# A macaron block with a recurrent time mix: x1 normalised on ScalarE, zero rows in the down weights, other instruction orders

## The edit

The normalised x1, which is the residual of the time mix, is computed by ScalarE and no longer by GpSimd. The last tile of the down weights gets zeros in the rows behind its 48 (multiplied by a column of ones and zeros), so the early products with it take 128 rows. In the last chunk of the last feed-forward the fifth hidden tile isn't split: two plain f32 products take its place. The lists of calls of all four compute engines are permuted, in the start, in the steady round and towards the end; the calls of the last chunk's last feed-forward keep their order.

```diff
@@ tensor
             def early_down(k, c):
...
-                rows = P if k < FULL else ILAST
...
-                      [(acc[c][:, t, :], hid1[0:rows, k % 2, ...], w_dr[0:rows, k, :])
+                      [(acc[c][:, t, :], hid1[:, k % 2, ...], w_dr[:, k, :])
...
             def down(s, c, it):
...
                 for p in range(IP):
+                    if (s, c, p) == (1, NC - 1, IP - 1):
+
+                        pe.wait_ge(v_h[1], upto(IP, p, c + 1))
+                        q = SLOTS[TILES.index(("C", p))]
+                        whole((False, False), [(down_bank[1][:, t, :], hval[:, q, t * P:(t + 1) * P], w_dr[:, FULL - 1, :])
+                                               for t in range(TT)])
+                        pe.wait_ge(*lo_of("C", p, c + 1))
+                        continue
...
             def steady(it):
                 a, b, c, f, d = it + AHEAD, it, it - 1, it - 2, it - 3
                 time_mix(b, 0)
+                time_mix(b, 1)
                 transposes(2, c, z12_tok, (a_xn2, c + 1))
                 down(1, d, it)
-                time_mix(b, 1)
+                time_mix(b, 2)
+                transposes(3, f, z03_tok, (v_zl[3], f + 1))
                 ck(c, 0, it)
-                time_mix(b, 2)
                 ck(c, 1, it)
-                transposes(3, f, z03_tok, (v_zl[3], f + 1))
                 ck(c, 2, it)
+                cr(c)
                 ck(c, 3, it)
-                cr(c)
                 gate_up(("C", 0), f, it)
+                transposes(1, b + 1, z12_tok, (a_xn1, b + 2))
                 cv(c, 0)
                 cv(c, 1)
-                transposes(1, b + 1, z12_tok, (a_xn1, b + 2))
...
@@ scalar
             def weight_hi(n):
...
+                if ORDER[n] == ("dn", IP - 1):
+
+                    act.wait_ge(g_rows, 2)
+                    split_hi(w_dr[:, FULL - 1], leaves[n % 2][:, 0, 0:C])
+                    act.activation(w_dr[:, FULL], leaves[n % 2][:, 0, C:], ACT.Identity, scale=rows[:, 0:1]).then_inc(a_whi, 1)
+                    return
...
+            def normed(b):
+                act.wait_ge(g_rs[1], b + 1)
+                need(act, g_x12, b)
+                need(act, a_z[2], b)
+                for t in range(TT):
+                    ins = act.activation(y[:, t], xs[:, b, t], ACT.Identity, bias=shift2[:, 0, t:t + 1], scale=scale2[:, 0, t:t + 1])
+                ins.then_inc(a_y, 1)
...
             def hidden_hi(tile, c, free):
...
-                    split_hi(hid[0][:, hid_pair(tile)], values)
+                    if (stage, c) == ("C", NC - 1):
+                        split_hi(hid[0][0:ILAST, hid_pair(tile).start + 1], values[0:ILAST, 1])
+                    else:
+                        split_hi(hid[0][:, hid_pair(tile)], values)
...
             def steady(it):
...
+                normalise(3, f, z03_tok, xs[:, f], [(p_t[0], min(a, LATE)), (p_t[3], f)])
                 cmk_hi(c)
                 wkv_exps(b, 1)
-                normalise(3, f, z03_tok, xs[:, f], [(p_t[0], min(a, LATE)), (p_t[3], f)])
+                sigmoid_exp(b)
                 relu(c, 0, it)
-                sigmoid_exp(b)
+                normed(b)
                 relu(c, 1, it)
+                relu(c, 2, it)
...
@@ gpsimd
+            pool.memset(rows[:], 1.0).then_inc(g_rows, 1)
+            pool.wait_ge(g_rows, 1)
+            pool.affine_select(out=rows[:], in_=rows[:], compare_op=ALU.is_ge, fill=0.0, base=ILAST - 1,
+                               pattern=[[0, 1]], channel_multiplier=-1).then_inc(g_rows, 1)
...
             def hidden_lo(tile, c):
...
-                    pool.tensor_tensor(hid[1][:, at], whole[:, 0], hid[0][:, at].bitcast(F32), ALU.subtract)
+                    if (stage, c) != ("C", NC - 1):
+                        pool.tensor_tensor(hid[1][:, at], whole[:, 0], hid[0][:, at].bitcast(F32), ALU.subtract)
...
-            def normed(b):
-                pool.wait_ge(g_rs[1], b + 1)
-                need(pool, g_x12, b)
-                need(pool, a_z[2], b)
-                for t in range(TT):
-                    ins = pool.tensor_scalar(y[:, t], xs[:, b, t], scale2[:, 0, t:t + 1], shift2[:, 0, t:t + 1],
-                                             ALU.mult, ALU.add)
-                ins.then_inc(g_y, 1)
```

## What the kernel has to compute

```python
def ffn(x):                                  # HIDDEN 256, INTER 688, w = lut[idx]
    h = silu(x @ lut[gate_idx].T) * (x @ lut[up_idx].T)
    return h @ lut[down_idx].T

def attn(x):
    xn = layer_norm(x, ln1_w, ln1_b); xx = time_shift(xn)
    xk, xv, xr = (xn * m + xx * (1 - m) for m in (tmk, tmv, tmr))
    k, v, sr = xk @ Wk.T, xv @ Wv.T, sigmoid(xr @ Wr.T)
    x = x + (sr * wkv(time_decay, time_first, k, v)) @ Wo.T    # wkv: a scan over the tokens
    xn2 = layer_norm(x, ln2_w, ln2_b); xx2 = time_shift(xn2)
    ck, cr = (xn2 * m + xx2 * (1 - m) for m in (cmk, cmr))
    return x + sigmoid(cr @ Wcr.T) * (square(relu(ck @ Wck.T)) @ Wcv.T)

x = x + 0.5 * ffn(layernorm(x))
x = x + attn(layernorm(x))
x = x + 0.5 * ffn(layernorm(x))
```

## The kernel as it stood

| what | value |
|---|---|
| time, median of 3 runs | 412.42 us (412.16 to 413.12) |
| the profiled execution's own time | 412.37 us |
| its span in the trace | 410.6 us |
| TensorE busy | 376.8 us (92%) |
| VectorE busy | 328.1 us (80%) |
| ScalarE busy | 285.9 us (70%) |
| GpSimd busy | 206.4 us (50%) |

### One profiled run, no edit

One profiled execution on the slowest core, in us unless ns is written; L12 is line 12 of the kernel. 1 busy time (PEld: TensorE's weight loads), 2 busy tenths in 40 slices (PEclk: granted clock), 3 DMA queues, 4 the chain that ended last, 5 costly groups with the idle time before them and its releaser, 6 DMA issues. The chain is left out here.

```text
span 410.6 us, 7550 instructions
## 1 busy us (share of the span) xinstructions
PE 376.8 (92%) x2644; PEld 349.8 (85%) x2644; DVE 328.1 (80%) x586; ACT 285.9 (70%) x514; POOL 206.4 (50%) x284
## 2 busy tenths in 40 slices
PE   0287899998989999999999999999999999999996
PEld 0165788688988989999999999999999999999995
DVE  3999999635789989988989998998998999673422
ACT  5999997945686874874777686586497496536322
POOL 5400000596844563394567649539547555835333
PEclk9999999999999999999999999999999999999999
DMA  7910001120000000000000000000000000000000
GB/s 204 290 47 1 2 0 66 64 77 3 2 0 2 0 2 1 2 2 0 2 26 2 2 26 2 2 26 2 0 15 15 0 2 26 2 2 26 2 27 26
DMA packets 10245, 10.21 MB, mean 25 GB/s; under 512 B 1456, under 2 KB 8800, under 8 KB 10208
## 3 DMA queue, kind: packets, MB, share of 16 engines
q1 hardware_dynamic: 10208, 9.74, 7.5%
HBM read 7.64 MB, written 2.10 MB: 24 GB/s over the span
## 5 line engine op out<-in xcount | busy, mean ns | idle before, releaser
L1768 POOL TENSOR_TENSOR hid_lo<-hval,hid_hi 128x512 fp32r<-128x512 f32 x56 | 75.1, 1347 | 45.6 <-ACT hid_hi L734 45.5
L397 PE MATMUL gu<-z_hi,w_gu_hi 128*128 128x256 f32 (+1 forms) x264 | 68.0, 289 | 2.4 <-issue 1.2
L397 PE MATMUL gu<-z_hi,w_gu_lo 128*128 128x256 f32 (+1 forms) x264 | 65.1, 278 | 0.0
L734 ACT CAST hid_hi<-hval 128x512 fp32r<-128x512 f32 x68 | 41.8, 618 | 30.1 <-DVE hval L1250 21.2
L397 PEld LDWEIGHTS gu<-z_hi,w_gu_hi 128*128 128x128 f32 (+1 forms) x264 | 49.3, 187 | 3.4 <-issue 1.6
L744 ACT ACTIVATE leaf<-bits,lutb,lutd 128x512 f32<-128x512 int32 (+1 forms) x69 | 48.7, 776 | 3.4 <-DVE bits L1161 3.3
L397 PEld LDWEIGHTS gu<-z_hi,w_gu_lo 128*128 128x128 f32 (+1 forms) x264 | 49.3, 187 | 0.3
L397 PE MATMUL gu<-z_lo,w_gu_hi 128*128 128x256 f32 (+1 forms) x264 | 44.2, 278 | 0.1
L397 PEld LDWEIGHTS gu<-z_lo,w_gu_hi 128*128 128x128 f32 (+1 forms) x264 | 36.3, 187 | 0.3 <-DVE z_lo L1154 0.3
L397 PE MATMUL gu<-cmk_hi,w_ck_hi 128*128 128x256 f32 x128 | 35.1, 307 | 0.0
L1260 DVE TENSOR_TENSOR hval<-sil,gu 128x512 f32<-128x512 f32 x32 | 21.6, 678 | 13.9 <-POOL hid_lo L1768 9.9
(11 more groups left out here) (197 smaller groups left out, 1144.6 us busy)
## 6 DMA issues: line engine op xcount, KB each, us to landing
out<-xs SPq DMA_DIRECT2D x8, 256.0 KB, 2.1
w_sq<-in_square SPq DMA_DIRECT2D x5, 256.0 KB, 4.0
xs<-in_x SPq DMA_DIRECT2D x2, 512.0 KB, 4.9
xs<-in_x SPq DMA_DIRECT2D x4, 256.0 KB, 5.4
raw_ck<-in_wck SPq DMA_DIRECT2D x2, 512.0 KB, 4.3
raw_cv<-in_wcv SPq DMA_DIRECT2D x4, 256.0 KB, 3.6
idx_gu<-in_gate SPq DMA_DIRECT2D x5, 128.0 KB, 3.7
idx_gu<-in_up SPq DMA_DIRECT2D x5, 128.0 KB, 4.8
```

The lines of the kernel that those rows point to most:

```text
L397: mm = pe.matmul(o, l, m, start=first, stop=last, skip_group_check=True)
L734: return act.copy(dst, src)
L1768: pool.tensor_tensor(hid[1][:, hid_pair(tile)], whole, hid[0][:, hid_pair(tile)].bitcast(F32), ALU.subtract).then_inc(lo_of(stage, p, 1)[0 ...
```

## Forecast, written ahead of the run

TensorE was taken to bound the kernel from 140 to 380 us. From 412.4 us, 0.8 us for the tail and 1.2 us for the first 140 us were subtracted, giving 410.4 us, between 407.6 and 413.2.

## On the chip

New time over old: 0.9978, so close to no change.

| what | before | after |
|---|---|---|
| time, median | 412.52 us (412.09 to 413.68, 17 runs) | 411.70 us (411.45 to 412.25, 17 runs) |
| span of the profiled execution | 410.6 us | 410.0 us |
| TensorE busy | 376.8 us | 376.9 us |
| VectorE / ScalarE / GpSimd busy | 328.1 / 285.9 / 206.4 us | 319.4 / 289.5 / 191.9 us |

The ratio is 0.9978 with a 95% interval of 0.9971 to 0.9985: faster by 0.8 us where 2.0 us had been forecast.

A forecast was written before the change was run, and what follows sets the result against it.

The forecast's parts named there:

- the tail: End of the kernel: GpSimd drops a 0.74 us subtraction and narrows a cast, four short products remain; 0.8 us saved.
- the new orders: First 140 us: about 1.2 of TensorE's 10.05 idle microseconds between 20 and 140 us come back.
- that stretch: From 140 to 380 us: TensorE busy 238.80 of 240 us, same matmuls, so at most 1.2 us can be saved.
- The steady orders: Order of calls in the steady rounds: counted as even, no time gained or lost.
- ScalarE can carry the normalised x1: About 8.9 us of GpSimd work moves to ScalarE, which has 76 us slack in the long stretch; counted as nothing.
- The strongest way to the other side: Steady rounds: a new 0.6 us TensorE wait in each of five costs 3 us, giving 413.4 us; slower 0.18.

The follow-up runs named there:

- with 64 bytes: The kernel before with an unused nine-column tile where the change puts its own, moving the tiles behind it by 64 bytes: 413.44 us, ratio 1.0023.

## Afterwards

### Why the prediction was right in direction and wrong in size

The prediction added 0.8 us from the tail and 1.2 us from the new orders in the first 140 us, counted the steady rounds as even, and came to 410.4 us. Measured were 411.7 us (0.9978 of the time before, interval 0.9971 to 0.9985). The main cause of the gap is a term that the sum didn't have: the change's one-column tile moved the tiles allocated behind it by 32 bytes against the weights, and with that the fp32r products ran slower. With this tile allocated last and all else as changed, the kernel took 407.91 us; with it ahead of all tiles, so that all moved together, 408.71 us; with it last, but z and the two tiles behind z moved by 32 bytes, 411.53 us. The move thus gave back 3.0 to 3.8 us of a gain of 3.8 to 4.6 us. That the direction came out right is in part luck: the tail's saving alone wouldn't have made up for that loss, and the savings that did, in the early part and in the rounds, stood in the sum at nothing.

- "The matmuls of that stretch stay the same, so what moves between other engines there can save at most the 1.2 us of idle time": this is the step that failed. It takes the same products for the same time, and the sum has no term for products that get slower. In four steady rounds neighbouring fp32r products were 116.4 ns apart before and 118.3 ns after, and TensorE, idle for 0.43 us before and 0.00 us after, needed 132.53 us instead of 132.33. With the old addresses, that is with the one-column tile allocated last, the same orders need 131.20 us. So the move cost 1.33 us in these rounds and hid what the orders had gained there.
- The steady orders counted as even: wrong by 132.33 - 131.20 = 1.13 us, more than the 0.43 us of idle time that the profile shows there. A product counts as busy for about 0.28 us, and the next one normally starts 0.12 us after it, so a wait of less than about 0.16 us behind a product shows as no idle time. In three of the four rounds before, TensorE's transposes of the next chunk's tokens (`z_tok`) waited for ScalarE, and ScalarE for a term (`shift`) that GpSimd computed, without a pause, behind the normalised x1 (`y`) and two subtractions:

```profile
246.16 1.09 POOL L1792 TENSOR_SCALAR y<-xs,scale,shift 128x256 f32<-128x256 f32 x2
247.22 2.55 POOL L1768 TENSOR_TENSOR hid_lo<-hval,hid_hi 128x512 fp32r<-128x512 f32 x2
...
253.06 0.20 POOL L1755 TENSOR_TENSOR shift<-scale,nmean 128x4 f32<-128x4 f32 x1
...
253.30 1.09 ACT L812 ACTIVATE z_tok<-xs,shift,scale 128x256 f32<-128x256 f32 x2 [0.88 <-POOL shift L1755]
...
254.45 0.66 PE L476 MATMUL bankT<-ident,z_tok 128*128 128x128 f32 x4
```

In the four rounds the first of these transposes started 115, 331, 320 and 607 ns after the product ahead of it, and the second 163 to 167 ns after the first. With the new orders at the old addresses it is 119 and 110 ns in every round; ScalarE is done 0.48 us before:

```profile
246.61 0.35 POOL L1790 TENSOR_TENSOR shift<-scale,nmean 128x4 f32<-128x4 f32 x1
...
248.24 1.09 ACT L827 ACTIVATE z_tok<-xs,shift,scale 128x256 f32<-128x256 f32 x2
...
249.81 0.60 PE L477 MATMUL bankT<-ident,z_tok 128*128 128x128 f32 x4
```

These places make up 1.1 of the 1.13 us.

- The tail, 0.8 us: right in mechanism and nearly in size. From the last hidden product to the last residual it went from 3.63 to 2.64 us, 0.99 us. The f32 products end last, as the prediction had thought possible: GpSimd ends at 405.76 us, and the last four short products start behind the f32 ones, at 405.87 us. (The subtraction that was dropped is that of the fifth hidden tile; the prediction calls it the fourth.)
- The new orders, 1.2 us in the first 140 us: wrong. The idle time between 20 and 140 us rose from 10.05 to 10.86 us. The early part did get shorter, by 84.29 - 82.81 = 1.48 us, but not by its orders. Its last products, which take turns on four banks, start at 75.82 us before and at 75.91 us after, and take 8.47 us before and 6.90 us after:

```profile
75.91 1.89 PE L405 MATMUL bankT<-w_dr,hid 128*128 128x256 f32 x8
...
82.81 0.38 PE L477 MATMUL bankT<-ident,z_tok 128*128 128x128 f32 x2
```

That is the work of the zero rows, to which the prediction gave no price at all: full 128-row products in place of 48-row ones between others of 128 rows. With the zero rows and the new tail alone, in the old orders, these products take 7.17 us and the kernel 410.28 us. The middle lost instead: from the first transposes to the first steady round it is 114.08 us before and 114.70 us with the new orders at the old addresses; at the moved ones 115.44 us. Two lines of the waits of TensorE there (for whom; us in total, times, longest), before:

```profile
PE gu L397 <- DVE hval L1253: 1.2, 1, 1.2
...
PE bankA L403 <- DVE y L1384: 0.4, 1, 0.4
```

and three of after:

```profile
PE bankT L477 <- ACT z_tok L827: 1.3, 3, 0.6
PE gu L399 <- DVE hval L1284: 1.2, 1, 1.2
PE bankA L405 <- DVE y L1415: 0.9, 1, 0.9
```

The wait for the hidden values stayed at 1.2 us. New is that TensorE comes to its transposes three times before ScalarE has normalised the tokens (1.3 us), and the wait for VectorE's sum grew from 0.4 to 0.9 us.

- ScalarE can carry the normalised x1, and since neither engine sets the pace the move counts nothing: the first half holds in the rounds, where an operation takes 0.597 us on ScalarE against 0.554 us on GpSimd and TensorE never waits. The second half doesn't hold: GpSimd's x1 stood in the chain to TensorE's transposes shown above, at 1.09 us a round. What this move is worth by itself wasn't tried apart from the orders, which also put GpSimd's `shift` ahead of its subtractions; the two together, at the old addresses, are 410.28 - 407.91 = 2.4 us.
- The strongest way to the other side, a new wait of 0.6 us in each of five steady rounds, didn't come: there is no wait in them (and there are four such rounds). The slowdown that came needed none.

What stays open: why the relative place matters. z moved against the weights and also against the tiles that other engines work on, two of which moved with it, and no run separates these; products whose operands hadn't moved slowed too. The Trainium skill, page "SBUF — State Buffer", section "Who interferes with whom", gives TensorE two independent read ports, one for the moving operand and one for the weight load, and says that TensorE never waits on another engine. By these statements alone no product would slow down when tiles move by 32 bytes; here the products of the low part of z went from 114.1 to 119.5 ns, and the measurement decides.

### What to carry to other kernels

When TensorE is busy without a gap, read its pace, not its busy share: compare the distance between the same neighbouring products before and after, and look at the starts around each place where it can wait, since a short wait hides in the busy time of the product ahead of it. Allocate new small tiles last, so that a change doesn't move operands it has nothing to do with; and when a change disappoints without a new wait, first give the old tiles their old addresses back. Where the products of a short last tile take turns with full ones, try filling its rows with zeros.

### What the runs showed of the hardware that was not expected

The pace of fp32r products of 128x256 lies between 113.3 and 121.6 ns at full granted clock, by the kind of product, the layout of the tiles and, less, the orders. It doesn't follow the place within 64 bytes, and the same move makes some products faster (down: 119.3 to 114.4 ns with 64 bytes) and others slower (`w_cv`: 113.3 to 119.1 ns).

A change between f32 products of 128 and of 48 rows cost about 0.2 us: behind each, two records came 305 to 310 and 320 ns after the ones ahead of them, where 216 ns is usual.

A change from f32 to fp32r looks in the starts as if it cost a slot, and doesn't. In the kernel before, behind four f32 transposes (timeline):

```profile
321.24 0.37 PE L397 MATMUL gu<-z_hi,w_gu_hi 128*128 128x256 f32 x1
321.45 0.28 PE L397 MATMUL gu<-z_hi,w_gu_lo 128*128 128x256 f32 x1
321.56 0.28 PE L397 MATMUL gu<-z_hi,w_gu_hi 128*128 128x256 f32 x1
```

The second product starts 0.21 us after the first, the third 0.11 us after the second. But the first starts only 0.03 us after the last transpose, where a transpose otherwise takes 0.11 us before the next start. The 0.24 us from the last transpose to the second product are the time of a transpose and a product, within 0.01 us.

In the early part of the kernel after, TensorE waited 4.64 us for ScalarE, and its granted clock fell when it had gone on (timeline):

```profile
30.89 1.51 PE L452 MATMUL gu<-z0q_hi,w_gu_hi 128*128 128x512 f32 x4 [4.64 <-ACT z0q_hi L743]
32.20 1.91 PE L452 MATMUL gu<-z0q_lo,w_gu_hi 128*128 128x512 f32 x4
...
36.03 1.17 PE L452 MATMUL gu<-z0q_hi,w_gu_hi 128*128 128x512 f32 x4 [0.56 <-DVE hid L1237]
37.04 1.10 PE L452 MATMUL gu<-z0q_lo,w_gu_hi 128*128 128x512 f32 x4
...
39.33 1.13 PE L405 MATMUL bankT<-w_dr,hid 128*128 128x256 f32 x4 [0.25 <-ACT w_dr L743]
```

The mean granted clock was 0.94 from 28 to 32 us and 0.63, a mix of the two levels (1.2 and 2.4 GHz), from 32 to 36 us:

```profile
28.00:32.00 4.00, 1.11 (x4) 0.79 (x5) 3.60 (x9) 4.00 (x7) 1.40 (x4) 0.94 0.01 2
32.00:36.00 4.00, 3.47 (x9) 2.45 (x8) 4.00 (x8) 3.98 (x6) 0.00 (x0) 0.63 0.01 2
```

The four products with `z0q_lo` took 1.91 us there and 1.10 us at full clock. It didn't set the end of the early part: ScalarE was busy for 3.98 of these 4 us all the same, and TensorE waited again behind the slow products, 0.56 us for VectorE at 36.03 us and 0.25 us for weights from ScalarE at 39.33 us. From there to the end of the early part it had no wait.
